# Input stage in the group order 0, 1, 3, 2, with the warming products of TensorE placed anew

**Profile.** The page is one execution under the profiler, slowest core; times in us unless marked ns, Lnnn a source line. Parts: engine busy times, 40 slices in busy tenths (PEclk is TensorE's granted clock), DMA queues, the critical chain, the costliest instruction groups (busy, mean ns, idle before and its releaser), DMA issues. The chain is left out here.

```text
span 360.6 us, 6774 instructions; the slowest of 8 cores (360.0 to 360.6 us)
## 1 busy us (share of the span) xinstructions
PE 345.1 (96%) x2190; PEld 285.9 (79%) x2190; DVE 258.5 (72%) x638; ACT 225.8 (63%) x525; POOL 198.6 (55%) x206
## 2 busy tenths in 40 slices
PE   7998899999999989999999999999999979999997
PEld 7785678888888878678888888888798757777886
DVE  4788798777785854599867668665467867778745
ACT  2679775766684656677576568545751568787722
POOL 2423668778788326256877878924861414434410
DMA  6100000000000020000000000004500000000000
GB/s 173 56 0 1 2 0 0 3 1 3 0 2 0 0 68 1 2 0 0 3 1 2 1 0 2 0 3 134 161 0 2 1 2 0 3 2 2 2 2 15
DMA packets 6987, 5.83 MB, mean 16 GB/s; under 512 B 1060, under 2 KB 6438, under 8 KB 6824
## 3 DMA queue, kind: packets, MB, share of 16 engines
q1 hardware_dynamic: 6948, 5.39, 5.2%
q10 hardware_dynamic: 4, 0.00, 0.0%
HBM read 5.26 MB, written 0.13 MB: 15 GB/s over the span
## 5 line engine op out<-in xcount | busy, mean ns | idle before, releaser
L1159 POOL TENSOR_TENSOR g_dgl<-g_dg,g_dgh 128x512 fp32r<-128x512 f32 x28 | 36.2, 1292 | 21.7 <-ACT g_dgh L1227 21.7
L1159 POOL TENSOR_TENSOR g_dul<-g_du,g_duh 128x512 fp32r<-128x512 f32 x32 | 41.4, 1293 | 5.4 <-ACT g_duh L1221 5.4
L1159 POOL TENSOR_TENSOR g_hl<-work,g_hh 128x512 fp32r<-128x512 f32 x32 | 41.4, 1294 | 3.2 <-ACT g_hh L1240 3.2
L1207 ACT ACTIVATE work<-g_G 128x512 f32<-128x512 f32 x30 | 18.0, 600 | 36.6 <-PE g_G L67 36.5
L1491 DVE TENSOR_TENSOR g_hTl<-g_H,g_hTh 128x512 fp32r<-128x512 f32 x31 | 21.4, 690 | 17.7 <-ACT g_hTh L1234 17.6
L2112 POOL TENSOR_SCALAR t_pr<-t_pr,t_rinv 128x256 f32<-128x256 f32 (+1 forms) x32 | 18.3, 585 | 27.1 <-DVE t_rinv L2327 26.9
L1470 DVE SCALAR_TENSOR_TENSOR work<-work,g_G 128x512 f32<-128x512 f32 x30 | 20.5, 682 | 12.4 <-ACT work L1207 9.4
L1227 ACT ACTIVATE g_dgh<-g_dg 128x512 fp32r<-128x512 f32 x32 | 20.3, 634 | 10.0 <-DVE g_dg L1521 10.0
L2140 ACT ACTIVATE t_pr<-t_pr,t_nmin 128x256 f32<-128x256 f32 (+1 forms) x32 | 19.5, 611 | 9.2 <-DVE t_nmin L2319 9.2
L1521 DVE TENSOR_TENSOR g_dg<-g_B,g_w 128x512 f32<-128x512 f32 x32 | 21.8, 683 | 4.1 <-PE g_B L67 4.1
L1234 ACT ACTIVATE g_hTh<-g_H 128x512 fp32r<-128x512 f32 x31 | 18.8, 605 | 7.0 <-PE g_H L1343 7.0
(11 more groups left out here) (452 smaller groups left out, 1105.9 us busy)
## 6 DMA issues: line engine op xcount, KB each, us to landing
raw_wqkv<-in_w_qkv SPq DMA_DIRECT2D x1, 1536.0 KB, 8.2
x<-in_x SPq DMA_DIRECT2D x4, 256.0 KB, 5.1
raw_we<-in_We SPq DMA_DIRECT2D x1, 512.0 KB, 5.7
wout<-in_w_out SPq DMA_DIRECT2D x1, 512.0 KB
mask<-in_mask SPq DMA_DIRECT2D x1, 384.0 KB
gv<-in_ttt_gate SPq DMA_DIRECT2D x1, 256.0 KB, 6.3
gv<-in_ttt_val SPq DMA_DIRECT2D x1, 256.0 KB, 6.3
proj<-in_ttt_proj SPq DMA_DIRECT2D x1, 256.0 KB, 6.6
```

The source lines that it names most:

```text
L1159: pool.tensor_tensor(dst, src, high.bitcast(F32), ALU.subtract).then_inc(made, 1)
```

**Old kernel.**

| | before |
|---|---|
| median of 3 runs | 362.76 us (362.67 to 363.0) |
| the profiled execution: its own time | 362.33 us |
| its span, slowest core (all cores 360.0 to 360.6) | 360.6 us |
| TensorE busy, share of the span | 345.1 us, 96% |
| VectorE, ScalarE, GpSimd busy | 258.5, 225.8, 198.6 us |
| TensorE busy from 24 to 32, 32 to 36, 36 to 40, 40 to 50 us | 8.00, 2.58, 3.87, 8.80 us |
| TensorE busy in each 10 us from 50 to 120 us | 10.00 us |
| granted clock of every core | 1.00 |

**Reference program.**

```python
x = x + attn_a(layernorm(x))
# in attn_a, for all 2048 tokens:
qkv = x @ qkv_w + qkv_b
q, k, v = split(qkv)                                  # 16 heads of 8
q = q / (norm(q) + 1e-6) * qn_scale + qn_bias         # per head
k = k / (norm(k) + 1e-6) * kn_scale + kn_bias
def loss_fn(p):
    h = swish(k @ p['gate']) * (k @ p['val'])
    return mean((h @ p['proj'] - v) ** 2)
for _ in range(2):
    grads = grad(loss_fn)(theta)
    theta = {n: theta[n] - 0.1 * newton_schulz(grads[n], 5) for n in theta}
o = swish(q @ gate) * (q @ val) @ proj @ proj_w + proj_b
```

**Patch.** It reorders the input stage. Statistics are taken in the order 0, 1, 3, 2 and apart from their aggregation; groups 0, 1 and 2 are normed on VectorE and group 3 on GpSimd. The small constants move from VectorE additions to a bias of ScalarE's square root, a bias pass of ScalarE or an addition on GpSimd. The warming products go from 15, 3, 7, 4 and 10 to 13, 3, 3, 3, 2 and 4. The bias product of a projection is issued ahead of its wait for the turned group. The first unit keys are turned into two banks, of which VectorE and ScalarE read one each; three of the value groups, the splits of later keys and of the projection weights move to other slots or engines.

```diff
+    STATS = (0, 1, 3, 2)
...
         load_x(0)
         load_x(1)
         sp.dma_start(self.w[:, :], k.a["qkv_w"]).then_inc(f["w"], 16)
+        load_x(3)
+        sp.dma_start(k.gv[:, 0:HID], k.a["ttt_gate"]).then_inc(f["gv"], 16)
         load_x(2)
-        load_x(3)
+        sp.dma_start(k.gv[:, HID:2 * HID], k.a["ttt_val"]).then_inc(f["gv2"], 16)
         for n, name in enumerate(("qn_scale", "qn_bias", "kn_scale", "kn_bias")):
             sp.dma_start(self.narrow[:, n:n + 1], column(k.a[name])).then_inc(f["cols"], 16)
-        sp.dma_start(k.gv[:, 0:HID], k.a["ttt_gate"]).then_inc(f["gv"], 16)
-        sp.dma_start(k.gv[:, HID:2 * HID], k.a["ttt_val"]).then_inc(f["gv2"], 16)
...
     def norm(self, e, g):
-        e.wait_ge(f["root"], g + 1)
+        e.wait_ge(f["root"], self.STATS.index(g) + 1)
...
         pool.wait_ge(f["cst"], 4)
         pool.wait_ge(f["bias2"], 1)
+        pool.wait_ge(self.s_xn[0], 1)
         pool.tensor_tensor(self.bias2[low_row, :], bias[low_row, :], self.bias2[low_row, :].bitcast(F32), ALU.subtract).then_inc(f["bias2"], 1)
         pool.wait_ge(f["bias2"], 2)
-        self.norm(pool, 1)
+        self.norm(pool, 3)
+        self.guard_beside(pool, 1)
         for n in range(2):
             half = slice(n * HID, (n + 1) * HID)
             pool.wait_ge(f["gvh"], n + 1)
             pool.tensor_tensor(k.gvl[:, half], k.gv[:, half], k.gvh[:, half].bitcast(F32), ALU.subtract).then_inc(f["gvl"], 1)
+        self.guard_beside(pool, 2)
+        self.guard_beside(pool, 3)
     def pool_in_slot(self, pool, s):
         k, f = self.k, self.s
         if s == 0:
             pool.wait_ge(f["pTs"], 2)
             pool.tensor_tensor(k.pTl[:, :], k.projT[:, :], k.pTh[:, :].bitcast(F32), ALU.subtract).then_inc(f["pTl"], 1)
-            pool.wait_ge(f["projh"], 1)
-            pool.tensor_tensor(flat(k.projl[:, :, :]), flat(k.proj[:, :, :]), flat(k.projh[:, :, :]).bitcast(F32), ALU.subtract).then_inc(f["projl"], 1)
-        elif s in (1, 2, 3):
-            self.low_T(pool, s)
+        elif s in (1, 3, 4):
+            self.low_T(pool, {1: 1, 3: 2, 4: 3}[s])
+            if s == 1:
+                pool.wait_ge(f["projh"], 1)
+                pool.tensor_tensor(flat(k.projl[:, :, :]), flat(k.proj[:, :, :]), flat(k.projh[:, :, :]).bitcast(F32), ALU.subtract).then_inc(f["projl"], 1)
         elif s == NT + 5:
             self.low_T(pool, self.QUERY)
...
     def norm_root(self, act, g):
         k = self.k
-        act.wait_ge(self.s["var"], g + 1)
-        act.activation(k.rstd[:, self.rows(g)], k.guarded[:, self.rows(g)], ACT.Sqrt).then_inc(self.s["dev"], 1)
-
-    def norm_shifted(self, act, g):
-
-        k = self.k
-        act.wait_ge(self.s["shift"], 1)
-        if g > 1:
-            act.wait_ge(self.s["xT"], g - 1)
-        for n in range(RT):
-            t = g * RT + n
-            last = act.activation(self.xn[:, g % 2, n * P:n * P + P], k.x[:, t, :], ACT.Identity,
-                                  bias=self.shift[:, t:t + 1], scale=k.rstd[:, t:t + 1])
-        last.then_inc(self.s_xn[g], 1)
+        act.wait_ge(self.s["var"], self.STATS.index(g) + 1)
+        act.activation(k.rstd[:, self.rows(g)], k.moments[:, self.rows(g), 1], ACT.Sqrt, bias=self.eps[:, :]).then_inc(self.s["dev"], 1)
...
     def length(self, act, i):
         act.wait_ge(self.s["ss"], i + 1)
-        act.activation(self.ssq[:, i, :], self.ssq[:, i, :], ACT.Sqrt).then_inc(self.s["rt"], 1)
+        act.activation(self.ssq[:, i, :], self.ssq[:, i, :], ACT.Sqrt).then_inc(self.s["len"], 1)
+
+    def guard(self, act, i):
+        act.wait_ge(self.s["len"], i + 1)
+        act.activation(self.ssq[:, i, :], self.ssq[:, i, :], ACT.Identity, bias=self.tiny[:, :]).then_inc(self.s["rt"], 1)
+
+    def guard_beside(self, pool, i):
+        pool.wait_ge(self.s["len"], i + 1)
+        pool.wait_ge(self.s["rt"], i)
+        pool.tensor_scalar(self.ssq[:, i, :], self.ssq[:, i, :], 1e-6, 0.0, ALU.add, ALU.add).then_inc(self.s["rt"], 1)
...
         self.norm_root(act, 0)
         act.wait_ge(f["bias"], 32)
         act.activation(self.bias2[:, :], self.bias[:, :], ACT.Copy).then_inc(f["bias2"], 1)
         self.keep_xT(act, 0)
         self.norm_root(act, 1)
-        self.norm_root(act, 2)
+        self.high_weights(act, 0, "gv")
         self.square(act, 0)
-        act.wait_ge(f["gv"], 16)
-        act.activation(k.gvh[:, 0:HID], k.gv[:, 0:HID], ACT.Copy).then_inc(f["gvh"], 1)
-        self.norm_shifted(act, 2)
         self.norm_root(act, 3)
         self.keep_xT(act, 1)
+        self.norm_root(act, 2)
+        self.length(act, 0)
+        self.guard(act, 0)
+        self.square(act, 1)
         self.keep_xT(act, 2)
-        self.square(act, 1)
-        self.length(act, 0)
+        self.length(act, 1)
+        self.keep_xT(act, 3)
+        self.high_weights(act, 1, "gv2")
+        self.square(act, 2)
         act.wait_ge(f["pT"], 1)
-        for dst in (k.projT, k.pTh):
-            act.activation(dst[:, :], self.p_bank, ACT.Copy).then_inc(f["pTs"], 1)
-        self.keep_xT(act, 3)
-        self.square(act, 2)
-        act.wait_ge(f["gv2"], 16)
-        act.activation(k.gvh[:, HID:2 * HID], k.gv[:, HID:2 * HID], ACT.Copy).then_inc(f["gvh"], 1)
-        self.length(act, 1)
-        self.scaled(act, 0)
+        act.activation(k.pTh[:, :], self.p_bank, ACT.Copy).then_inc(f["pTs"], 1)
         self.square(act, 3)
         self.length(act, 2)
+        self.scaled(act, 0)
         self.length(act, 3)
         act.preload_act_table(ACT.Derivative_silu)
+
+    def high_weights(self, act, n, loaded):
+        half = slice(n * HID, (n + 1) * HID)
+        act.wait_ge(self.s[loaded], 16)
+        act.activation(self.k.gvh[:, half], self.k.gv[:, half], ACT.Copy).then_inc(self.s["gvh"], 1)
     def scalar_in_slot(self, act, s):
         k, f = self.k, self.s
         if s == 0:
             self.take_values(act, 0, "vTa")
+            self.scaled(act, 1)
+        elif s == 1:
             act.activation(flat(k.projh[:, :, :]), flat(k.proj[:, :, :]), ACT.Copy).then_inc(f["projh"], 1)
-            self.take_values(act, 1, "vTa")
-        elif s == 1:
+        elif s == 2:
             self.high_rows(act, 0)
-            self.scaled(act, 1)
-        elif s == 2:
             self.scaled(act, 2)
+        elif s == 3:
             self.high_rows(act, 1)
-        elif s == 3:
             self.scaled(act, 3)
...
     def scalar_in_slot(self, act, s):
         elif s == NT + 2:
             self.length(act, self.QUERY)
+            self.guard(act, self.QUERY)
...
     def project(self, pe, i):
         kind, bank = 0 if i == self.QUERY else 1, self.K[i]
         if i == self.QUERY:
             pe.wait_ge(self.s_sw, NT)
-        else:
-            pe.wait_ge(self.s["xTs"], i + 1)
         pe.matmul(bank, self.ones_r[:, :], self.bias2[:, kind * P:kind * P + P].unsqueeze(1).broadcast_to([BOTH, RT, P]),
                   start=True, stop=False)
+        if i < self.QUERY:
+            pe.wait_ge(self.s["xTs"], i + 1)
...
     def values(self, pe, g):
         if g == 0:
+            pe.wait_ge(self.s["kT"], 1)
+        elif g == 1:
             pe.wait_ge(self.s["pTs"], 2)
-        elif g == 1:
-            pe.wait_ge(self.s["unit"], 1)
         elif g == 2:
-            pe.wait_ge(self.s["vTa"], 2)
+            pe.wait_ge(self.s["kl"], 1)
         else:
-            pe.wait_ge(self.s["kl"], 1)
+            pe.wait_ge(self.s["vTs"], 2)
...
     def turn_unit(self, pe, i):
-        for n in range(RT):
-            last = pe.transpose(self.T[i][:, n * P:n * P + P], self.unit[i][:, n * P:n * P + P], self.k.ident[:, :])
+        for bank in [self.T[i]] + [self.K[0]] * (i == 0):
+            for n in range(RT):
+                last = pe.transpose(bank[:, n * P:n * P + P], self.unit[i][:, n * P:n * P + P], self.k.ident[:, :])
...
-        idle(self.K[0], 15)
+        idle(self.K[0], 13)
         self.turn(pe, 0)
         idle(self.K[3], 3)
-        pe.wait_ge(f["rep"], 2)
         pe.wait_ge(f["bias2"], 2)
         pe.wait_ge(f["w"], 16)
         self.project(pe, 0)
-        idle(self.K[3], 7)
+        idle(self.K[3], 3)
         self.turn(pe, 1)
+        self.project(pe, 1)
         pe.wait_ge(f["proj"], 16)
         for n in range(NC):
             last = pe.transpose(self.p_bank[:, n * P:n * P + P], k.proj[:, n, :], k.ident[:, :])
         last.then_inc(f["pT"], 1)
-        idle(self.K[3], 4)
-        self.turn(pe, 2)
-        self.project(pe, 1)
-        self.turn(pe, 3)
+        pe.wait_ge(f["rep"], 2)
         pe.wait_ge(f["cols"], 64)
         pe.matmul(self.T[0][:, 0:4], self.repeat[:, :, :].rearrange("p g d -> p (g d)"), self.narrow[:, :], start=True, stop=True).then_inc(f["spread"], 1)
+        idle(self.K[3], 3)
+        self.turn(pe, 2)
+        idle(self.K[3], 2)
+        self.turn(pe, 3)
         self.project(pe, 2)
+        self.project(pe, 3)
         pe.wait_ge(f["spread"], 2)
         self.turn_unit(pe, 0)
-        self.project(pe, 3)
```

(107 more changed lines are left out.)

**Estimate beforehand.** TensorE, without idle time from 50 us on, was taken as the bound, so gains could come only before the first gate product and in the first slots: 1.3 + 0.9 = 2.2 us, 362.76 - 2.2 = 360.6 us, range 359.0 to 362.1.

**Outcome.** Run time stayed within half a per cent, down by 0.34%.

The kernel after takes 361.39 us (median of 11 runs, ten of them between 360.53 and 362.96) against 362.67 us; the ratio is 0.9966, with a 95% interval of 0.9951 to 0.9981. That is 1.28 us less, where 2.2 us were forecast.

What follows compares the result with a forecast made beforehand.

Steps and rivals of the forecast that it cites:

- the ten last warming products: Ahead of the first gate product: these 2.40 us, until 24.7 us, and not the keys, set its start; now four.
- the term of 1.3 us: End of the input stage: the first gate product starts at 23.2 us, counted as 1.3 us won.
- Two warming products fewer: Ahead of the loop: four instructions fewer let the first turn start about 0.8 us sooner.
- The second turn: Input stage: group 1, normed on VectorE instead of GpSimd, is turned near 11.3 us instead of 13.1.
- The unit keys of group 0: Input stage: ready about 2 us sooner, but turned behind projections 2 and 3, and turned twice.
- The low part of the split keys: Ahead of the first gate product: expected near 23 us, after the high part near 22 us.
- Another 0.9 us: First slots: gain from two waits removed, after part is lost to copies given to VectorE.
- two waits that went away in the first slots: TensorE's 0.41 us for a values copy at the first hidden tile's turn; VectorE's 0.98 us for GpSimd.
- moved values: Slots 2 to 4: a danger that values moved there stall the loop, part of the way to 363.6 us.
- The copies on VectorE: First slots: two copies of 0.7 us given to VectorE cost some of the gain there.
- The strongest way to the other side: GpSimd's group 3 norm exceeds 3.13 us, later turns slip 2 us, moved values stall the loop: 363.6 us; slower, chance 0.07.

**Why the prediction was right in its direction and too large.**

**The main cause.** The kernel became faster because VectorE's first swish product, the first use of the first gate product, starts 1.76 us sooner (24.73 us instead of 26.49, median of the cores). It does so because VectorE's in-order queue ahead of it became shorter, and with the queue the two other chains that end there, ScalarE's table load and the gate product. Before, the queue held the split of the first keys (1.35 us), a sum of squares, two small additions and the divisions of two groups, and had no pause until the swish product at 26.3 to 27.0 us, depending on the core. ScalarE's table load hung on that sum of squares, and ScalarE's input to the swish product came just in time (begun 0.70 us ahead of it, as in the kernel after, where VectorE waits for it). The gate product was late too, by only 0.2 us less: after, the swish product starts 2.26 us behind the gate product on every core, before it was 2.47.

In the kernel after, the division of group 1 is done near 17 us, when VectorE is idle, the additions are gone, the split takes 0.69 us, the table load is over before the gate product, and VectorE even pauses 0.53 us for the gate product's result: now the gate product sets the path. With that division alone put back, the kernel lost 0.6 us of core span with the first gate product in its place: about a third of the 1.8 us. The rest of the queue's shortening was read from the traces and not isolated. A shorter queue with the gate product in its old place was not run either; by the 2.26 us it could have won about 0.2 us (an estimate: 26.49 less 24.02 and 2.26).

**The path, wrong.** The prediction said that the ten last warming products set the start of the first gate product, at 24.5 us, and counted 1.3 us for starting it earlier, as if the gate product alone were on the path. The start moved by 1.54 us, so the size fits, but the reason does not. With the products cut from ten to four in the kernel before, the gate came 0.7 us sooner and the time stayed (ratio 1.0004); with two, and GpSimd kept off the split of the keys, 1.24 us sooner and the time stayed again (0.9999). VectorE's queue ended later. By the estimate above the earlier gate product was needed for the gain, but by itself it was worth nothing; that the term of 1.3 us came near the 1.76 us won at the swish product is luck, as nothing in the prediction priced the queue or the table load.

**The input stage, in part wrong.** Two warming products fewer were to let the first turn start 0.8 us sooner. It started at 7.57 us in both kernels (median of the cores), and on the slowest core it then waited 0.47 us for VectorE's norm. The second turn was put at 11.3 us instead of 13.1, which is what the slowest cores show. The unit keys of group 0, the keys divided by their lengths, were expected 2 us sooner and not to be turned sooner, since two projections stand ahead. VectorE had them at 16.3 us instead of 19.4; TensorE turned them at 19.55 us, against 19.51 before. The low part of the split keys was put near 23 us and was there at 22.6 on the slowest core, with the split begun at the same time in both kernels. So the new order of the groups did not bring the first keys forward; it emptied VectorE's queue behind them.

**The slots, a cost left out.** Another 0.9 us was counted for two waits that went away in the first slots. Both went. The first, for a copy of values at the turn of the first hidden tile, brought nothing: that turn comes 1.7 us behind the swish product in both kernels. From the swish product to VectorE's first error 0.90 us were won, and from there to the second error 0.86 us were lost again. That loss is on TensorE: the products for the values of group 2 were moved between the turn of the first error and the next gate product, which now comes 1.49 us behind that turn instead of 0.63. ScalarE and VectorE wait for it, and VectorE works without a pause only from then on, 6.4 us to the second error in both kernels. The prediction named moved values as a danger and gave them no term in its sum. The copies on VectorE, which it did count as a cost, are a second loss: with one of them given back to ScalarE, core spans fell by 0.65 us, about the copy's 0.74 us, while the time from the first back product to the second error stayed at 7.83 us. That TensorE's moved products make the loss behind the first error is read from the traces; no run moves them back. Together the slots gave 0.04 us of the 0.9.

**The run to run loss, not foreseen.** The sum 1.76 + 0.04 = 1.80 us is what the profiled execution gained; the median gained 1.28. In three of the ten runs one core has a granted clock of 0.995, and the run takes 362.32 to 362.96 us; the other seven take 360.53 to 361.43, with a median of 360.96, 1.7 us under the kernel before. In 53 runs of the kernel before that lie beside the experiments no core is at 0.995. The cause is a new place in VectorE's queue: the statistics of group 3, which wait for the third load of x, stand ahead of the norm of group 1, which TensorE needs. When the load is late, TensorE runs dry ahead of the second turn, and on some cores its clock then falls to the lower level. With that load issued two places later, 21 of 32 core records showed it and the kernel took 364.89 us; with the statistics moved behind the norm as well, two of 32, and the four runs took 361.03 to 362.58 us. In the load order of the kernel after, that move alone gave 360.77 us with no such core in five runs; this last count could be chance, as five runs on the same chip with the statistics ahead, those with one division put back, had none either, while the pair with the late load is hardly chance. With four more warming products behind the first projection and two ahead of the first turn no core fell in eight runs, which can be chance too, and core spans were 0.7 us longer.

The strongest way to the other side, to 363.6 us, was GpSimd needing much more than 3.13 us for the norm of group 3, and the values moved into later slots stalling the loop. The norm took 3.20 us; the values did stall the loop, by the 0.86 us above.

**What to carry to other kernels.**

- A product that starts late behind warming is not yet on the path: ask what its result waits for on the next engine. Here two cuts that brought the product 0.7 and 1.24 us forward were worth nothing, and one division taken out of VectorE's queue was worth 0.6 us. When several chains end within a few tenths of a us of each other, as here, all have to be shortened, and the one left longest takes over the path.
- In an in-order queue, work that waits for a load must not stand ahead of work whose data are there and which TensorE needs. The cost shows only in some runs, as one core at a lower clock, and so in the median and not in the fastest trace: look at the cores of all runs.
- Warming products are free only where TensorE would wait. Six of them in the wrong place cost 0.7 us. Moving one group of statistics back in VectorE's queue cost nothing (core spans 358.5 us against 358.7), and with the late load it took the cores at a lower clock from 21 of 32 to two.
- A product moved to a slot where TensorE seems to have room can still stand ahead of the one that two other engines wait for: here 1.0 us of values products cost 0.86 us.

**What the hardware showed beyond the expected.**

With the load of group 3 issued two places later, the granted clock fell in 21 of 32 core records. In the profiled run of that kernel TensorE waited 1.3 to 2.4 us ahead of the second turn on all eight cores; six fell, and two stayed at 1.00 after waits of the same length (1.56 and 2.20 us). Falling costs more than the wait: two cores of that run waited 2.20 us each, and the one whose clock fell took 362.7 us, the other 360.2. On the core at 362.7 us a projection of 1.16 us took 2.08 us, and the granted clock was 0.55 from 12 to 16 us and 0.60 from 16 to 20:

```profile
12.00:16.00 4.00, 3.46 (x13) 2.66 (x14) 3.96 (x21) 1.68 (x5) 2.13 (x3) 0.55 0.00 0
16.00:20.00 4.00, 4.00 (x22) 3.65 (x22) 1.92 (x5) 0.77 (x2) 1.07 (x2) 0.60 0.02 6
```

In slices of 1 us the clock of this core reads 0.50 from 13 to 18 us, which is 1.2 GHz, the lower of the two levels, 1.2 and 2.4 GHz. The Trainium skill, "TensorE: Matmul & The Clock Gate", section "HAM oscillation — how this bites in real kernels", tells of the same pattern in another kernel: TensorE waits for data, is throttled, and the next products start cold. The trace agrees on this core, whose second turn took 1.12 us instead of 0.60; on another core of the run the turn behind a wait of 1.60 us took 0.66 us, and the clock fell at about 14.0 us, 1.5 us after the wait.

A GpSimd instruction on 128 x 512 beside it stretched VectorE's subtraction from 0.69 to 1.35 us; moved by one place, it stretched an addition on 128 x 64 from 0.18 to 0.98 us. A sum of squares that overlapped the same GpSimd instruction was not stretched (0.68 us). The Trainium skill, "SBUF — State Buffer", section "SBUF: two separate sides", has VectorE and GpSimd take one pair of ports by an exclusive lock for a whole instruction. The traces agree in kind: GpSimd's instruction ran from 22.61 to 23.90 us, and the addition, begun at 22.98, ended at 23.96. Moving GpSimd's work away from one instruction of a full VectorE queue only moves the loss to the next.
